# Setup of a graph-convolution tokeniser rebuilt: x loaded once, the product kept whole in SBUF, the loop's operand fetched from DRAM per group

### What does this kernel compute?

```python
def _layer(x, A, W, b, g, be, m, v, relu):
    x = jnp.einsum('btvc,co->btvo', x, W)
    x = jnp.einsum('uv,btvo->btuo', A, x)
    x = x + b
    x = (x - m) * (g * jax.lax.rsqrt(v + EPS)) + be
    if relu:
        x = jax.nn.relu(x)
    return x
x = _layer(x, A, W0, b0, g0, be0, m0, v0, relu=True)    # 3 -> 128
x = _layer(x, A, W1, b1, g1, be1, m1, v1, relu=True)    # 128 -> 128
x = _layer(x, A, W2, b2, g2, be2, m2, v2, relu=False)   # 128 -> 64
h = x.mean(axis=2)
h = jnp.concatenate([h, txt], axis=1)
h = h + _L0_attn_ref(_layernorm(h, axis=-1), ...)
h = h + _L0_ffn_ref(_layernorm(h, axis=-1), ...)
```

### Which lines change?

x is loaded once, in five slabs that stay in SBUF; the maximum is reduced from the same slabs. ScalarE copies each unit of the product unscaled to SBUF (`z_whole`). When all 20 are there and the scale is known, the split goes slab by slab (four units in one instruction on ScalarE and one on VectorE). Each slab is stored to DRAM with four transfers, as rows indexed by group. zk and its copies are gone; the loop fetches a group's operand from DRAM with eight transfers (four quarters, each twice). The loads of `band` and some memsets move to GpSimd, the high parts of two constants to ScalarE, and steps of VectorE's constants are put in another order.

```diff
-    zs = nc.dram_tensor("z_parts", [ZK, QUART, 2, CIN, ZROWS], F16, kind="Internal").ap()
+    zs = nc.dram_tensor("z_rows", [QUART, 2, CIN, GROUPS, GV], F16, kind="Internal").ap()
...
-def load_region(sp, zk, zs, i, done):
-
-    k0, k1 = REGIONS[i]
-    for q in range(QUART):
-        for r0 in (32 * q, 32 * q + 6):
-            sp.dma_start(zk[r0:r0 + 6, k0 * ZROWS:k1 * ZROWS].rearrange("r (k e) -> r k e", e=ZROWS),
-                         zs[k0:k1, q].rearrange("k w c e -> (w c) k e")).then_inc(done, 16)
...
-        XP = V * ZK // XLOADS
-        xs = sb("xs", [P, 2, XW])
+        ZP = CIN * ZF
+        xs = sb("xs", [V, ZK, XW])
+        zf = sb("z_whole", [P, ZN, GV])
...
-        zp = sb("zp", [P, SLOTS, 2, GV + 1], F16)
...
+        def slab(t, k):
+            return t[0:ZP, k * QUART:(k + 1) * QUART]
...
-                def load_x(j):
-
-                    if j < XLOADS:
-                        src = x_v.rearrange("v k w -> (v k w)").rearrange("(i p w) -> i p w", i=XLOADS, w=XW)[j]
-                        dst = xs[0:XP, j % 2, :]
-                    else:
-                        src = x_v[:, j - XLOADS]
-                        dst = xs[0:V, j % 2, :]
-                    sp.dma_start(dst, src).then_inc(x_loaded[j % 2], 16)
-
-                load_x(0)
-                load_x(1)
-                sp.wait_ge(band_clear, 1)
-                for ph, f, r, v, n in pieces:
-                    c0 = BAND0[ph] + (f - SPAN[ph][0]) * V
-                    sp.dma_start(band[r:r + n, c0:c0 + V], AT[v:v + n, :]).then_inc(band_loaded, 16)
-                for j in range(2, XLOADS + 2):
-                    sp.wait_ge(x_reduced, j - 1)
-                    load_x(j)
                 for k in range(ZK):
-                    for q in range(QUART):
-                        n = k * QUART + q
-                        sp.wait_ge(zhi_done, n + 1)
-                        sp.wait_ge(zlo_done, n + 1)
-                        sp.dma_start(zs[k, q].rearrange("w c (f e) -> (c f) w e", f=ZF),
-                                     zp[0:CIN * ZF, n % SLOTS, :, 0:GV]).then_inc(z_stored[n % SLOTS], 16)
-                    if k + 2 < ZK:
-                        load_x(XLOADS + k + 2)
-                    if k + 1 == REGIONS[0][1]:
-                        sp.wait_ge(ones_filled, 1)
-                        for slot in z_stored:
-                            sp.wait_ge(slot, EARLY // SLOTS * 16)
-                        load_region(sp, zk, zs, 0, z_loaded[0])
-                for slot in z_stored:
-                    sp.wait_ge(slot, ZN // SLOTS * 16)
+                    sp.dma_start(xs[:, k, :], x_v[:, k]).then_inc(x_loaded[k], 16)
+                for k in range(ZK):
+                    sp.wait_ge(zhi_done, k + 1)
+                    sp.wait_ge(zlo_done, k + 1)
+                    f0, even, units = k * ZF, ZF - 1, slice(k * QUART, (k + 1) * QUART)
+                    for c in range(CIN):
+                        sp.dma_start(zs[:, :, c, f0:f0 + even].rearrange("q w f e -> f q w e"),
+                                     zp[c * ZF:c * ZF + even, units]).then_inc(z_stored[k], 16)
+                    sp.dma_start(zs[:, :, :, f0 + even].rearrange("q w c e -> c q w e"),
+                                 zp[even:ZP:ZF, units]).then_inc(z_stored[k], 16)
...
-                act.wait_ge(var_ready, 3)
-                nc.scalar.activation(rc[:, 1, :], rc[:, 0, :], ACT.Sqrt).then_inc(root_ready, 1)
-                nc.scalar.activation(r1[:, 1, :], r1[:, 0, :], ACT.Sqrt).then_inc(root_ready, 1)
-                nc.scalar.activation(r2[:, 1, :], r2[:, 0, :], ACT.Sqrt).then_inc(root_ready, 1)
-
+                def z_whole(n):
+                    act.wait_ge(z_ready, n + 1)
+                    nc.scalar.activation(zf[0:ZP, n, :], ps[0:ZP, n % BANKS, 0:GV], ACT.Identity).then_inc(zf_done, 1)
+
+                def roots():
+
+                    act.wait_ge(var_ready, 3)
+                    nc.scalar.activation(rc[:, 1, :], rc[:, 0, :], ACT.Sqrt).then_inc(root_ready, 1)
+                    nc.scalar.activation(r1[:, 1, :], r1[:, 0, :], ACT.Sqrt).then_inc(root_ready, 1)
+                    nc.scalar.activation(r2[:, 1, :], r2[:, 0, :], ACT.Sqrt).then_inc(root_ready, 1)
+
+                roots()
+                for n in range(ZN):
+                    z_whole(n)
+                act.wait_ge(zf_done, ZN)
                 act.wait_ge(sz_ready, 1)
-                for n in range(ZN):
-                    act.wait_ge(z_ready, n + 1)
-                    if n >= SLOTS:
-                        act.wait_ge(z_stored[n % SLOTS], n // SLOTS * 16)
-                    nc.scalar.activation(zp[0:CIN * ZF, n % SLOTS, 0, 0:GV], ps[0:CIN * ZF, n % BANKS, 0:GV],
-                                         ACT.Identity, scale=sz[0:CIN * ZF, :]).then_inc(zhi_done, 1)
+
+                def z_high(k):
+                    nc.scalar.activation(slab(zp, k)[:, :, 0, :], slab(zf, k), ACT.Identity,
+                                         scale=sz[0:ZP, :]).then_inc(zhi_done, 1)
+
+                z_high(0)
+                act.wait_ge(w_scaled, 1)
+                nc.scalar.activation(AThi[:], band[:], ACT.Identity, scale=sc[:, 4:5]).then_inc(hi_made, 1)
+                z_high(1)
+                nc.scalar.activation(W1hi[:], w1[:], ACT.Identity, scale=sc[:, 7:8]).then_inc(hi_made, 1)
+                for k in range(2, ZK):
+                    z_high(k)
...
+                pool.memset(band[:], 0.0).then_inc(band_clear, 1)
...
-                two = float(np.array([1.0, 1.0], np.float16).view(np.float32)[0])
-                zk2 = zk[:].bitcast(F32)
-                for i, (k0, k1) in enumerate(REGIONS):
-                    if i == len(REGIONS) - 1:
-                        pool.wait_ge(max_ready, 1)
-                        pool.partition_all_reduce(mxa[:], mx[:], P, RMAX).then_inc(max_all, 1)
-                    end = ZCOLS if k1 == ZK else k1 * ZROWS
-                    pool.memset(zk2[:, k0 * ZROWS // 2:end // 2], two).then_inc(ones_filled, 1)
+                pool.wait_ge(band_clear, 1)
+                for ph, f, r, v, n in pieces:
+                    c0 = BAND0[ph] + (f - SPAN[ph][0]) * V
+                    pool.dma_start(band[r:r + n, c0:c0 + V], AT[v:v + n, :]).then_inc(band_loaded, 16)
+                pool.memset(ones[:], 1.0).then_inc(pool_filled, 1)
+                pool.memset(stack[:], 0.0).then_inc(pool_filled, 1)
+                pool.memset(abar[:], 0.0).then_inc(pool_filled, 1)
+                pool.memset(W0K[:], 0.0).then_inc(pool_filled, 1)
+                pool.wait_ge(max_ready, 1)
+                pool.partition_all_reduce(mxa[:], mx[:], P, RMAX).then_inc(max_all, 1)
...
+                def x_max(k):
+                    dve.wait_ge(x_loaded[k], 16)
+                    v_.tensor_reduce(mx[0:V, 5 + k:6 + k], xs[:, k, :], AX_X, ALU.max,
+                                     apply_absolute_value=True).then_inc(x_reduced, 1)
...
-                for j in range(XLOADS):
-                    dve.wait_ge(x_loaded[j % 2], (j // 2 + 1) * 16)
-                    v_.tensor_reduce(mx[0:XP, 5 + j:6 + j], xs[0:XP, j % 2, :], AX_X, ALU.max,
-                                     apply_absolute_value=True).then_inc(x_reduced, 1)
-                dve.wait_ge(x_reduced, XLOADS)
-                link(v_.tensor_reduce(mx[0:XP, 1:2], mx[0:XP, 5:5 + XLOADS], AX_X, ALU.max))
+                for k in range(2):
+                    x_max(k)
...
+                x_max(4)
+                dve.wait_ge(x_reduced, ZK)
+                v_.tensor_reduce(mx[0:V, 1:2], mx[0:V, 5:5 + ZK], AX_X, ALU.max).then_inc(max_ready, 1)
+                dve.wait_ge(max_all, 1)
...
+                def z_low(k):
+                    dve.wait_ge(zhi_done, k + 1)
+                    v_.scalar_tensor_tensor(slab(zp, k)[:, :, 1, :], slab(zf, k), sz[0:ZP, :], slab(zp, k)[:, :, 0, :],
+                                            ALU.mult, ALU.subtract).then_inc(zlo_done, 1)
...
+                for k in range(3, ZK):
+                    z_low(k)
...
-                    j = XLOADS + k
-                    pe.wait_ge(x_loaded[j % 2], (j // 2 + 1) * 16)
+                    if q == 0:
+                        pe.wait_ge(x_loaded[k], 16)
                     if n >= BANKS:
-                        pe.wait_ge(zlo_done, n - BANKS + 1)
+                        pe.wait_ge(zf_done, n - BANKS + 1)
...
-                    sp.dma_start(zst[:, par, 0:GV], zk[:, bass.ds(it * GV, GV)]).then_inc(zst_loaded[par], 16)
+                    src = zs[:, :, :, bass.ds(it, 1)].rearrange("q w c one e -> q (w c) (one e)")
+                    for q in range(QUART):
+                        for r0 in (32 * q, 32 * q + 2 * CIN):
+                            sp.dma_start(zst[r0:r0 + 2 * CIN, par, 0:GV], src[q]).then_inc(zst_loaded[par], 16)
...
-                for i in range(1, len(REGIONS)):
-                    load_region(sp, zk, zs, i, z_loaded[1])
```

(177 more changed lines are left out.)

### Where does the old version spend its time?

One profiled execution on the slowest core, in us unless ns is written; L12 is line 12 of the kernel. 1 busy time (PEld: TensorE's weight loads), 2 busy tenths in 40 slices (PEclk: granted clock), 3 DMA queues, 4 the chain that ended last, 5 costly groups with the idle time before them and its releaser, 6 DMA issues. The chain is left out here.

```text
span 2046.7 us, 73424 instructions
## 1 busy us (share of the span) xinstructions
PE 1798.6 (88%) x25670; PEld 1546.0 (76%) x25701; DVE 1523.3 (74%) x4623; ACT 1233.2 (60%) x2911; POOL 861.9 (42%) x841
## 2 busy tenths in 40 slices
PE   2401299999999999999999999999958899999998
PEld 2401299999999999999999999999948477777776
DVE  3201188888888888888888888888857888888887
ACT  0100277777777777777777777777715466666665
POOL 5000123233332323232332323232214899999997
PEclk9999999999999999999999999999979899999999
DMA  3332200000000000000000000000022000000000
GB/s 116 75 74 60 61 18 19 17 19 17 19 17 17 19 17 19 17 19 17 19 17 17 18 17 19 17 19 17 13 57 62 1 0 0 0 0 0 0 0 31
DMA packets 60784, 48.85 MB, mean 24 GB/s; under 512 B 18368, under 2 KB 58108, under 8 KB 59772
## 3 DMA queue, kind: packets, MB, share of 16 engines
q1 hardware_dynamic: 58790, 47.72, 8.7%
q10 hardware_dynamic: 1972, 0.86, 0.2%
HBM read 19.92 MB, written 8.93 MB: 14 GB/s over the span
## 5 line engine op out<-in xcount | busy, mean ns | idle before, releaser
L681 POOL TENSOR_TENSOR y0lo<-y_whole,y0hi 125x384 f16<-125x384 f32 x410 | 376.2, 918 | 1048.0 <-ACT y_whole L639 1048.0
L643 ACT ACTIVATE z1hi<-ps 128x375 f16<-128x375 f32 x820 | 398.5, 486 | 341.2 <-PE ps L582 341.2
L706 DVE TENSOR_TENSOR z1lo<-ps,z1hi 128x375 f16<-128x375 f32 x820 | 449.8, 549 | 192.3 <-ACT z1hi L643 192.3
L581 PE MATMUL ps<-ATlo,y0hi 125*128 125x150 f16 x2460 | 584.6, 238 | 0.0
L580 PE MATMUL ps<-AThi,y0hi 125*128 125x150 f16 x2460 | 566.6, 241 | 2.0 <-POOL y0lo L681 2.0
L582 PE MATMUL ps<-AThi,y0lo 125*128 125x150 f16 x2460 | 564.5, 239 | 0.0
L711 DVE TENSOR_TENSOR y<-ps,negb 125x384 f32<-125x384 f32 x820 | 451.1, 550 | 29.6 <-PE ps L597 0.7
L595 PE MATMUL ps<-W1hi,z1hi 128*128 128x128 f16 x2460 | 459.3, 221 | 0.2 <-DVE y L711 0.2
L597 PE MATMUL ps<-W1hi,z1lo 128*128 128x128 f16 x2460 | 453.5, 219 | 0.0
L596 PE MATMUL ps<-W1lo,z1hi 128*128 128x128 f16 x2460 | 453.2, 219 | 0.0
L635 ACT ACTIVATE y0hi<-ps 125x384 f16<-125x384 f32 x820 | 404.8, 494 | 77.2 <-PE ps L560 77.2
(11 more groups left out here) (197 smaller groups left out, 2360.4 us busy)
## 6 DMA issues: line engine op xcount, KB each, us to landing
z_static<-zk SPq DMA_DIRECT2D x205, 93.8 KB, 1.9
pooled_rows<-stage SPq DMA_DIRECT2D x820, 2.5 KB
zk<-z_parts SPq DMA_DIRECT2D x16, 360.4 KB
xs<-in_x_v SPq DMA_DIRECT2D x3, 1201.2 KB
xs<-in_x_v SPq DMA_DIRECT2D x5, 720.7 KB
z_parts<-zp SPq DMA_DIRECT2D x20, 180.2 KB
parts<-pooled_rows SPq DMA_DIRECT2D x8, 256.0 KB, 6.1
h_rows<-h SPq DMA_DIRECT2D x16, 96.0 KB, 1.8
```

The costliest lines, as they stand in the source:

```text
L581: nc.tensor.matmul(o, hi, alo, start=False, stop=False, skip_group_check=True)
L643: nc.scalar.activation(z1hi[:, q, 0:GV], ps[:, Z1B + q % 2, 0:GV], ACT.Identity).then_inc(z1hi_done, 1)
L681: nc.gpsimd.tensor_tensor(y0lo[0:R, par, q, :], y0f[0:R, q, :], y0hi[0:R, par, q, :], ALU.subtract).then_inc(y0lo_by_pool, 1)
L706: nc.vector.tensor_tensor(z1lo[:, q, 0:GV], ps[:, Z1B + q % 2, 0:GV], z1hi[:, q, 0:GV], ALU.subtract).then_inc(z1lo_done, 1)
```

### How fast was the old version?

| what | value |
|---|---|
| profiled execution: its own time / its span | 2048.48 us / 2046.7 us |
| busy in the span: PE, DVE, ACT, POOL | 1798.6, 1523.3, 1233.2, 861.9 us |
| PE busy in 100 to 150 us | 0.00 of 50 us |
| PE busy in 210 to 250 us | 6.94 of 40 us |
| PE busy in 300 to 600 us | 300.00 of 300 us |
| share of the DMA engines' time in use, 50 to 100 us | 0.33, at 75 GB/s |
| share of the DMA engines' time in use, 300 to 600 us | 0.06, at 18 GB/s |

### What happened to the run time?

The edit saved 8.1% of the run time.

The changed kernel takes 1890.43 us, the median of four runs (1888.05 to 1891.53), against 2055.54 us of the kernel before: a ratio of 0.9186, 95% interval 0.915 to 0.9222, or 165 us less. The profiled execution has a span of 1889.7 us. The main cause in one line: the loop's operand is no longer copied back region by region through a queue that everything behind it shared; that alone is 111 of the 165 us, as the first experiment shows.

A forecast was written before the change was run, and what follows sets the result against it. The prediction took setup's transfer chain to delay the loop, with TensorE setting the loop's pace. The loop would effectively begin 150 us earlier, so 2053 minus 150 is 1903 us, range 1875 to 1945.

The forecast's parts named there:

- Main cause: Setup: a chain of transfers delays the first layer-0 matmul to 241.08 us; removing copies and second x load gains 150 us.
- Early product: Setup, TensorE: the product needs no maximum, starts near 10 us, and five slabs at 8.55 us end about 53 us.
- Term that was mis-sized: Setup: a slab's store at the old pace takes 4 x 3.25 = 13 us; all five stored between about 85 and 122.
- the loop starting near 72 us: End of setup: the loop starts near 72 us, after the product (about 53), some 5 us of split and one slab's store.
- The condition that it named only in passing: Slab stores in setup: a slab takes less than 13 us if the new cut of its rows spreads better.
- The loop: SyncE's issue per group: eight fetches 3.2 to 4.0 us, with stores at most 5.6, under the 6.13 us period; TensorE sets pace.
- The feared slowdown by SyncE: Loop: indexed fetches at 0.70 us make 7.2 us a group, 219 us more, ending near 2122 us; slower by over 1%: 0.05.

The follow-up runs named there:

- the first experiment: The kernel before with only its 24 region copies into zk removed, the loop fetching each group's operand from DRAM with eight transfers: 1941.84 us beside 2052.84, ratio 0.9455.

### Why was the prediction right?

The prediction forecast 1903 us, with all of the gain in setup; 1890.43 us was measured, after 2055.54. The main cause is the one it named, the copies of the loop's operand into a resident table: without them alone the old kernel is 111 us faster. Point by point:

- **Main cause.** It said that setup was a chain of transfers in which the copies of the operand from DRAM into a resident table held up the rest: one wait of 51.90 us behind the first copies, and the loop's first matmul at 241.08 us behind the others. With these copies alone removed, and the loop fetching each group from DRAM, the old kernel went from 2052.84 to 1941.84 us. That is 111 of the 165 us and close to 52 plus the 64 us from the others' issue (177.14 us in the old timeline) to that matmul.
- **Early product.** It said that the product of x needs no maximum, so that TensorE can start with the first slab. Holding the product back until the scale was known, in the changed kernel, cost 31 us (1921.51 against 1890.43 us). The remaining 20 us or so are a difference and were not measured apart. They belong to the single load of x and the split and stores by slab, which the prediction named, and to a part that it did not price: the reordered constants and the missing fill of the table, with which the scale is known at 41.63 instead of 55.78 us.
- **Term that was mis-sized.** It priced a slab's store at up to 13 us, by the old units' pace, so that the last slab would be down between 85 and 122 us and the loop would in effect begin near 90 us. In the trace SyncE issues a slab's four stores about every 4 us, the last one by 75.22 us, and the loop begins at 80.74 us; TensorE waits for no later group's operand. That is about 9 of the 13 us by which the forecast was high.
- **What it left out.** It had the loop starting near 72 us, behind the first slab's store. But SyncE's program issues the stores of all five slabs before its first fetch, at 76.91 us. With that order and 13 us a slab the loop would have begun past 120 us and the kernel ended near 1935 us (an estimate: 58 us for product and first split, plus five times 13). The faster stores made up for the order that it had missed, so the mechanism was right, and how near the sum came is partly luck.
- **The condition that it named only in passing** ("less if the new cut of its rows spreads better") turned out to decide whether there is a gain at all. With 41 rows to a transfer instead of 40 plus the odd ones, the changed kernel took 2060.16 us in one run, no better than the old: the stores moved 19 GB/s instead of 173.
- **The loop.** It forecast at most 5.6 us of issue a group inside a period of 6.13, which was one of two alternating values; the mean is 6.06 us before and after. Eight fetches take 3.13 and four stores 1.64 us, 4.77 together, and TensorE is busy 400.00 of 400 us. The feared slowdown by SyncE, 0.70 us a fetch, did not come: a fetch costs 0.39.

### What carries over to other kernels?

When an engine that otherwise sets the pace stands idle in setup, follow the transfers in their queue's order: a resident copy of an operand can cost more than fetching each piece when it is needed, if the issuing engine has the time in each period (here 4.77 of 6.06 us). Look at the DMA engines' share beside the GB/s when a store is slow: a share near 1/16 or 3/16 says that the shape may set the rate, not the amount, and cutting off an odd row can be worth a factor of nine. A full share is no proof of a full rate: look at how long one packet takes, since packets that slow each other down fill the share too. Work that does not need a global scale, like a linear product, can run before the scale is known if the result can be kept unscaled.

### What did the runs show of the hardware that was not expected?

- The same bytes in the same small pieces moved at 173 GB/s (share 61.5%) with 40 rows to a transfer and at 19 GB/s (6.9%) with 41.
- A transfer of one SBUF row written as 15 pieces still ran at one engine's share, 6.3% and 27 GB/s, in one packet of the whole row (30,750 bytes).
- The copies of six rows each gained little from more engines: in the kernel before 58 to 74 GB/s in the 10 us stretches between 90 and 130 us, at shares of 0.36 to 0.41; from GpSimd's queue 75 to 125 GB/s between 90 and 120 us (some stores among them), at 0.96 and over. A packet of one row took 1.14 us when rows were copied one at a time, 2.6 us in the kernel before and 5.2 us from GpSimd's queue, while the stores' packets of 750 bytes took 36 to 42 ns at any number of engines.
- A VectorE step on 128 x 4 values took 5.63 us while GpSimd filled a large table in SBUF (from 47.98 us, for 6.60 us), and 0.17 us in the changed kernel, where that fill is gone.
